# Embedding and row logits: steps of four token tiles instead of eight

### What is the reference?

```python
# n-gram embedding: three hashed tables, VOCAB = 125000, PRIME = 31
for n in (2, 3, 4):
    idx = _ngram_hash(byte_ids, n)
    gathered = tables[n][idx]
    out = out + jnp.pad(gathered, ((0, 0), (n - 1, 0), (0, 0)))
h = out / 4
...
# row attention on layernorm(h): its own layer norm, then q, k and the logits
mn = (m - mu) * jax.lax.rsqrt(var + EPS) * gamma + beta
q = (mn @ Wq).reshape(N, L, H, C)
k = (mn @ Wk).reshape(N, L, H, C)
...
att = jnp.einsum('slhc,tlhc->sth', q, k) * scale
att = jax.nn.softmax(att, axis=1)
...
# then: the rest of the row attention, causal attention, dense experts, a selective scan, 64 sparse experts
```

### Which lines change?

A step holds four tiles (`G = 4`), so there are 32 steps. A step has 12 gathers, two transposes, and projections, evictions and normed rows that are half as wide (256 columns instead of 512); each pair of heads takes 8 logit matmuls instead of 16. The PSUM tensor of q and k keeps 512 columns for each buffer, of which the first 256 are used. Every operation that a step has once is now issued 32 times instead of 16.

```diff
@@ -109,7 +109,8 @@
 
 
 def embed_and_logits(nc, kit, a, H, YT, LOGITS):
-    G = 8
+    G = 4
+    HALF = G // 2
     STEPS = TILES // G
     with ExitStack() as c:
         sb = lambda n, s, d=F32: kit.sb(c, n, s, d)
@@ -130,11 +131,11 @@
         ident = sb("ident1", [P, P])
         wqk = sb("wqk", [P, 8, P])
         gb = sb("gb", [P, 2])
-        yt = sb("yt_now", [P, 4, P])
-        qk = sb("qk", [P, 2, 2, 4 * P])
+        yt = sb("yt_now", [P, HALF, P])
+        qk = sb("qk", [P, 2, 2, HALF * P])
         zer = sb("zer", [P, 256])
-        ps_t = kit.ps(c, "ps_t", [P, 4, P])
-        ps_qk = kit.ps(c, "ps_qk", [P, 2, 2, 4 * P])
+        ps_t = kit.ps(c, "ps_t", [P, HALF, P])
+        ps_qk = kit.ps(c, "ps_qk", [P, 2, 2, 512])
         ps_att = kit.ps(c, "ps_att", [P, 4, SEQ])
         tok_in, w_in, rows_ready, cleared = sem("tok_in"), sem("w_in"), sem("rows_ready"), sem("cleared")
         picked = kit.indirect["picked"]
@@ -245,7 +246,7 @@
                     for p in range(4):
 
                         kit.hold(dve, proj, step * 4 + p + 1)
-                        dve.tensor_copy(qk[:, p % 2, 1, :], ps_qk[:, p % 2, 1, :]).then_inc(k_out, 1)
+                        dve.tensor_copy(qk[:, p % 2, 1, :], ps_qk[:, p % 2, 1, 0:HALF * P]).then_inc(k_out, 1)
             dve.wait_ge(att_done, 1)
             dve.tensor_copy(LOGITS[:], ps_att[:])
 
@@ -260,11 +261,11 @@
 
                 kit.hold(act, t_done, i + 1)
                 act.activation(yt[:], ps_t[:], ACT.Identity, bias=gb[:, 1:2], scale=gb[:, 0:1]).then_inc(yt_ready, 1)
-                act.activation(YT[:, bass.ds(i * 4, 4), :], ps_t[:], ACT.Identity, bias=gb[:, 1:2], scale=gb[:, 0:1]).then_inc(yt_ready, 1)
+                act.activation(YT[:, bass.ds(i * HALF, HALF), :], ps_t[:], ACT.Identity, bias=gb[:, 1:2], scale=gb[:, 0:1]).then_inc(yt_ready, 1)
                 for p in range(4):
 
                     kit.hold(act, proj, i * 4 + p + 1)
-                    act.activation(qk[:, p % 2, 0, :], ps_qk[:, p % 2, 0, :], ACT.Copy).then_inc(q_out, 1)
+                    act.activation(qk[:, p % 2, 0, :], ps_qk[:, p % 2, 0, 0:HALF * P], ACT.Copy).then_inc(q_out, 1)
 
         @block.tensor
         def _(pe):
@@ -274,22 +275,22 @@
             pe.matmul(ps_att[:].rearrange("p a t -> p (a t)"), zer[:, 0:P], zer[:], start=True, stop=False, skip_group_check=True)
 
             def project(p, b):
-                pe.matmul(ps_qk[:, b, 0, :], wqk[:, p, :], yt[:].rearrange("p a t -> p (a t)"), start=True, stop=True)
-                pe.matmul(ps_qk[:, b, 1, :], wqk[:, 4 + p, :], yt[:].rearrange("p a t -> p (a t)"), start=True, stop=True).then_inc(proj, 1)
+                pe.matmul(ps_qk[:, b, 0, 0:HALF * P], wqk[:, p, :], yt[:].rearrange("p a t -> p (a t)"), start=True, stop=True)
+                pe.matmul(ps_qk[:, b, 1, 0:HALF * P], wqk[:, 4 + p, :], yt[:].rearrange("p a t -> p (a t)"), start=True, stop=True).then_inc(proj, 1)
 
             def logits(p, i):
                 kit.hold(pe, q_out, i * 4 + p + 1)
                 kit.hold(pe, k_out, i * 4 + p + 1)
                 for h in range(2):
                     r = slice(64 * h, 64 * h + 64)
-                    for s in range(8):
+                    for s in range(G):
                         mm = pe.matmul(ps_att[r, p, :], qk[r, p % 2, 0, 64 * s:64 * s + 64], qk[r, p % 2, 1, 64 * s:64 * s + 64],
                                        start=False, stop=False, skip_group_check=True)
                 return mm
 
             with pe.Fori(0, STEPS) as i:
                 kit.hold(pe, ys_ready, i + 1)
-                for t in range(4):
+                for t in range(HALF):
                     tr = pe.transpose(ps_t[:, t, :], ys[:, 2 * t:2 * t + 2, :].rearrange("p a d -> p (a d)"), ident[:])
                 tr.then_inc(t_done, 1)
                 kit.hold(pe, yt_ready, 2 * i + 2)
```

### What did one profiled run look like?

One profiled execution on the slowest core, in us unless ns is written; L12 is line 12 of the kernel. 1 busy time (PEld: TensorE's weight loads), 2 busy tenths in 40 slices (PEclk: granted clock), 3 DMA queues, 4 the chain that ended last, 5 costly groups with the idle time before them and its releaser, 6 DMA issues. The chain is left out here.

```text
span 3826.5 us, 67415 instructions
## 1 busy us (share of the span) xinstructions
PE 2544.0 (66%) x17436; PEld 1645.3 (43%) x17436; DVE 2059.1 (54%) x4833; ACT 1304.6 (34%) x2512; POOL 1787.9 (47%) x1767
## 2 busy tenths in 40 slices
PE   2555559996888886999999963444313433189980
PEld 1333338886666662333333321222112323088880
DVE  2222223332788884666666647788775887211114
ACT  0111113322566662444444444555532111022220
POOL 6777730000333332333333225665551677577772
PEclk9777779998899998999999986666655555565565
DMA  1111110000100003000000001111210000154444
GB/s 28 24 25 24 25 22 11 11 12 19 31 12 0 0 1 127 0 0 0 0 0 0 0 15 75 68 66 57 87 55 24 22 26 25 42 133 125 129 120 133
DMA packets 195656, 150.69 MB, mean 39 GB/s; under 512 B 123383, under 2 KB 167701, under 8 KB 190451
## 3 DMA queue, kind: packets, MB, share of 16 engines
q1 hardware_dynamic: 118364, 91.32, 8.1%
q0 software_dynamic: 30720, 29.62, 3.3%
q10 hardware_dynamic: 46487, 28.82, 2.6%
HBM read 105.09 MB, written 46.73 MB: 40 GB/s over the span
## 5 line engine op out<-in xcount | busy, mean ns | idle before, releaser
L168 POOL DMA_INDIRECT gath<-in_emb,rows_now x384 | 396.3, 1032 | 128.5 <-issue 128.5
L2279 POOL DMA_INDIRECT ys_dram<-y,to x320 | 314.6, 983 | 128.9 <-issue 84.2
L1015 POOL TENSOR_TENSOR hid<-up,wide 126x512 f32<-126x512 f32 (+1 forms) x96 | 121.4, 1265 | 476.5 <-PE ps_d L1288 451.6
L1191 ACT ACTIVATE gate<-ps_g 128x512 f32<-128x512 f32 (+2 forms) x352 | 210.0, 597 | 373.4 <-PE ps_u L1260 284.1
L1945 POOL DMA_INDIRECT xs_dram<-rows,slot_now x256 | 265.5, 1037 | 114.5 <-issue 113.3
L1260 PE MATMUL ps_u<-xw,w 64*128 64x512 f32 x512 | 279.7, 637 | 0.0
L1259 PE MATMUL ps_g<-flt,w 64*128 64x512 f32 x512 | 279.4, 636 | 0.1
L1124 DVE TENSOR_TENSOR hid<-ps_u,gate 128x512 f32<-128x512 f32 x256 | 173.3, 687 | 161.0 <-ACT gate L1191 131.7
L2260 DVE CAST to<-x 128x4 uint32<-128x4 f32 x80 | 14.7, 184 | 327.8 <-DMA ys_dram<-y,to 324.8
L406 POOL COPY yt<-YT 128x128 f32 x64 | 18.5, 289 | 367.3 <-PE ps_vg L480 328.4
L293 PE MATMUL ps_t<-ident,ys 128*128 128x128 f32 x64 | 17.4, 428 | 234.2 <-DVE ys L244 234.2
(11 more groups left out here) (399 smaller groups left out, 7481.0 us busy)
## 6 DMA issues: line engine op xcount, KB each, us to landing
Bb<-bc_dram SPq DMA_DIRECT2D x16, 1024.0 KB, 4.7
Cb<-bc_dram SPq DMA_DIRECT2D x16, 1024.0 KB, 6.5
w<-in_moe_w ACTq DMA_DIRECT2D x160, 96.0 KB
w<-in_moe_w SPq DMA_DIRECT2D x160, 96.0 KB
xs_dram<-pad SPq DMA_DIRECT2D x8, 1320.0 KB, 15.2
x<-xs_dram SPq DMA_DIRECT2D x80, 132.0 KB, 2.5
bc_dram<-bc ACTq DMA_DIRECT2D x32, 256.0 KB, 2.0
got<-ys_dram SPq DMA_DIRECT2D x16, 512.0 KB, 5.2
```

The source lines that it names most:

```text
L168: pool.indirect_dma_start(gath[:, b, n, t, :], None, a[f"emb{n + 2}"], bass.IndirectOffsetOnAxis(ap=rows_now[:, b, n, t:t + 1], axis=0), b ...
L1015: pool.tensor_tensor(hid[r, j], up[r, j], wide_s[r, j], ALU.mult).then_inc(s["hid_p"], 1)
L1191: act.activation(gate[r, j % 4], ps_g[r, (j + b) % 2], ACT.Silu).then_inc(s["gated"], 1)
L2279: pool.indirect_dma_start(ys.rearrange("p t d -> (p t) d"), bass.IndirectOffsetOnAxis(ap=to[:, b, t:t + 1], axis=0), y[:, b, t, :], None, ...
```

### How long did it take before?

| what | value |
|---|---|
| measured time, median of 3 | 3831.87 us |
| profiled execution: time, span | 3828.29 us, 3826.5 us |
| busy over the span: PE, DVE, ACT, POOL | 2544.0, 2059.1, 1304.6, 1787.9 us |
| 20 to 200 us: POOL, DVE, PE busy; granted PE clock | 138.88, 44.98, 87.46 us; 0.80 |
| 200 to 400 us: POOL, DVE, PE busy; granted PE clock | 154.30, 55.48, 108.51 us; 0.73 |
| 400 to 530 us: POOL, DVE, PE busy; granted PE clock | 96.92, 37.23, 71.74 us; 0.71 |

### What did the forecast say?

The prediction took GpSimd's stream of 384 gathers to bound the stage. From 3831.9 us it took 10 for the shorter end and added 6 for the chain's excess, giving 3828 us, range 3818 to 3850.

### What happened to the run time?

The edit cost 0.62% of the run time.

The changed kernel takes 3852.18 us (median of 6 runs, 3848.93 to 3860.41), against 3828.68 us for the kernel before (6 runs, 3824.52 to 3832.68). The ratio is 1.0062, with a 95% interval of 1.0049 to 1.0075: slower by 0.6%, and 2 us above the upper end of the predicted range. The profiled execution took 3852.33 us, 24.0 us more than that of before (3828.29).

A forecast was written before the change was run, and what follows sets the result against it.

The forecast's parts named there:

- the gathers as the bound: GpSimd's stream of 384 gathers bounds the stage, with all its idle time put down to issue.
- the shorter last step: End of the stage: from the last rows' landing to the logits' copy about 18 us instead of 28.1, 10 us less.
- the danger: VectorE's chain through a step, 25.2 us before, does not halve and may take back the gain at the stage's end.
- the strongest rival: TensorE's slow spell returns every step, chain 16.9 us: 27 us less 10, so 3849 us; slower by over 0.2%: chance 0.30.
- the excess of the chain over the gathers: VectorE's chain against 16.06 us for 12 gathers: a mean excess of 0.2 us in 32 steps, 6 us.
- the last case: TensorE's slow spell keeps its length, covering the second projection and some logits too: a step of 16.4 to 16.9 us.
- the prediction's middle case: VectorE's chain through a four-tile step: TensorE slow only as far as the first projection, 15.5 us in all.
- the prediction's own sum: Whole kernel: 3831.9 us, less 10 at the stage's end, plus 6 of excess, gives 3828 us.
- the stream of gathers gain nothing: GpSimd's stream: the number of gathers does not change, so no gain; a step of 12 lasts about 16.06 us.

### Why was the prediction wrong?

**The cause.** The chain of work that VectorE follows through a step of four tiles, from its first rows to its last eviction, is longer than the gathers of that step. It took 17.08 us on average, where twelve gathers take 15.8 when nothing holds them up (with four buffers, 384 of them at 1.315 us each). So the gathers no longer set the pace of the stage, and 32 steps of the chain do. In the trace VectorE waits for gathers only before its first step, GpSimd waits 24 times for VectorE, and the logits are copied out at 577.27 us instead of 555.10: 22.2 of the 24.0 us that the profiled execution lost. When the chain was made shorter in two places, by loading ScalarE's table for the root ahead of its use and by matmuls of zeros in TensorE's idle time, the mean step fell to 15.81 us, VectorE waited for gathers again, in 23 steps, and the kernel took 3812.41 us, 0.43% less than the kernel before.

**What held.** The prediction had the gathers as the bound of the kernel before, the shorter last step, and the danger in the right place. From the last rows' arrival to the logits' copy it expected 10 us less; the traces show 9.3 (28.1 to 18.8). It also named the way to a slower kernel: the slow spell of TensorE returns in every step, the chain takes 16.9 us, and the time is 3849. That is what happened, with 17.08 us and 3852.18; it had been put down as the strongest rival and not as the forecast.

**What failed: the clock, and with it the excess.** The step that failed is the excess of the chain over the gathers. The prediction left open whether TensorE's shorter idle time would leave the clock up (14.3 us for a step), keep it low only as far as the first projection (15.5), or keep it low for as long as before (16.4 to 16.9), and settled on a mean excess of 0.2 us in each of 32 steps, 6 us, over a pace of 16.06 us for the gathers. Only the last case occurred, and the excess was 17.08 - 16.06 = 1.0 us, 33 us in all. In all 32 steps of the changed kernel the first projections ran slow, a pair of records in 1.19 us for q and 1.06 for k, against 0.67 and 0.59 in a step with the clock up; behind the first step TensorE had been idle for only 5.2 to 5.9 us ahead of the transposes before them, where it had been 11.8 to 13.3 in the kernel before. In one step the granted clock was 0.54, near the low level of 1.2 GHz, for the 6.7 us from the transposes to the end of the first logits, and 1.00 right behind. For the parts of a step (up to the root, the root, on to the first projection, that projection, the rest) the prediction's middle case had 4.1, 1.6, 2.6, 1.9 and 5.2 us, which add up to 15.4 and not to its 15.5; a traced step of 16.80 us took 4.0, 1.6, 2.8, 2.2 and 6.2. Most of what was missing lies behind the first projection, where the second one and the first logits ran slow too. With 33 us in place of 6, the prediction's own sum comes out: 3831.9 less 10 plus 33 gives 3855, and 3852.18 was measured.

**A smaller step.** The prediction had the stream of gathers gain nothing, at 16.06 us for twelve. With the chain made shorter in both places, twelve took 15.8, and the last gather started 8.0 us earlier than in the kernel before (516.3 against 524.3). In the changed kernel this could not show, as the gathers waited for the chain.

**How much of the chain is the clock.** With ten matmuls of zeros put into TensorE's idle time, steps in which the clock stayed up took 14.7 to 15.1 us. By that difference the slow spell costs 2.0 to 2.4 of the 17.08 us, and without it the chain would fit under the gathers' 15.8. That run alone took 3826.55 us, level with the kernel before, as the clock still fell in a part of the steps (mean 16.30 us). There are 32 slow spells in place of 16, one at the start of each burst of matmuls. With these matmuls the clock also fell in a burst that was already under way: it was at 0.51 from 201.3 to 211.5 us, in which the records show TensorE busy for all of the 10.20 us. The Trainium skill's page "TensorE: Matmul & The Clock Gate", section "Part 1: The HAM clock gate", says that "the default state is throttled, and activity releases the throttle". By that, a burst that finds the clock throttled starts at the low level of 1.2 GHz, and twice as many bursts pay for it twice as often: the trace agrees, with the 32 spells. It does not agree for the 10.20 us of activity at 0.51, which did not release the throttle; there the measurement decides.

**Two other readings fell.** That two buffers of half the size are too short a lead: with four of them, GpSimd's waits for freed buffers vanished, its last gather started 24.8 us earlier (515.8 against 540.6), and the logits were copied out at 577.4 us all the same; the kernel took 3854.29 us. And that the chain is a sum of fixed parts, so that 1.28 us less in it is 1.28 us less in a step: with the load of ScalarE's table moved ahead, the kernel took 3845.13 us, and 35.7 of the 41 us taken out of 32 steps came back as longer waits for the projections, as TensorE's clock rose later in some steps. Why the clock rose later in those steps stays open.

### What carries over to other kernels?

Before halving a step, set the chain that one engine follows in program order against the pace of the stream that it hides behind: here 25.2 us under 32.1 became 17.08 over 15.8, because two half steps took 34.2 us where one whole step had taken 25.2. Count among what does not halve the slow spell at the start of each burst of matmuls, read from records of the same shape at both speeds, and don't average over cases that exclude each other: here the slow spell came in every step of the profile before, and it did so in every step of the profile after. A wait for a freed buffer need not mean that there are too few buffers: here it told that VectorE was late.

### What was not expected of the hardware?

After 5.2 us without matmuls TensorE's clock was as reliably low as after 12, and with matmuls of zeros in its idle time it also fell in steps in which TensorE was idle for no more than 1.3 us at a time (10.2 us at 0.51, between stretches at 0.96 and 1.00). And a shorter chain ahead of TensorE went with a lower clock: with 3.5 to 4.5 us of idle time ahead of the transposes, after the table load had been moved, the granted clock from 200 to 400 us was 0.67 against the changed kernel's 0.69; some steps ran slow to the last projection and took up to 18.98 us, others 15.4.
